# Edge counts of a graph kernel from step columns: sources compared with "at most" and by Sign, then differenced

### What is the reference?

```python
def gat_layer(x, src, dst, W, a_s, a_d, b):
    h = x @ W
    e = leaky_relu((h @ a_s)[src] + (h @ a_d)[dst], 0.2)
    m = segment_max(e, dst)
    p = exp(e - m[dst])
    denom = segment_sum(p, dst)
    return segment_sum((p / (denom[dst] + 1e-16))[:, None] * h[src], dst) + b
```

### What was edited?

The source tiles become step columns. In even slots VectorE writes 2 x (node <= source), in odd slots ScalarE writes sign(source + 0.5 - node); the difference of neighbouring columns of either is 2 at the source and 0 elsewhere. The counts are then half the difference of neighbouring columns of the product: ScalarE copies the block's PSUM to `row1`, VectorE subtracts, and the factor one half is put into a later copy of ScalarE. The targets of all four slots of a group are made by one VectorE comparison, into one of two halves of `hot_dst`. ScalarE's squares and their semaphore are gone.

```diff
@@ -203,12 +203,11 @@
 
         count_room = flat(count_src)[0:EP]
         at_least = count_room[:, 0:NT * ET // 2].bitcast(BF16).rearrange("p (b t) -> p b t", b=NT)
-        hot_src, hot_dst = (count_room[:, c:c + EG * n // 2].bitcast(BF16).rearrange("p (s n) -> p s n", s=EG)
-                            for c, n in ((NT * ET, NP), (NT * ET + EG * NP // 2, P)))
+        hot_src = count_room[:, NT * ET:NT * ET + EG * NP // 2].bitcast(BF16).rearrange("p (s n) -> p s n", s=EG)
+        hot_dst = count_room[:, NT * ET + EG * NP // 2:NT * ET + EG * (NP // 2 + P)].bitcast(BF16).rearrange("p (s n) -> p s n", n=P)
 
         unused = [k_exp[:, 0, 0:N], k_exp[:, 1, 0:N], q_T[:, 0, 0:N], q_T[:, 1, 0:N], row1[:, 0:N]]
-        squares = count_room[:, NT * ET + EG * (NP + P) // 2:][:, 0:P].bitcast(BF16).rearrange("p (u n) -> p u n", u=2)
-        minus_dst = count_room[:, NT * ET + EG * (NP + P) // 2 + P:][:, 0:ET]
+        above_src = count_room[:, NT * ET + EG * (NP // 2 + P):][:, 0:ET]
         gat_pre = prob[:, 0:KD, :]
         xn_tok = gat_out[:, :, 0:D]
         zero_x = prob2[:, 0, 0:D]
...
@@ -561,9 +560,7 @@
             act.activation(gat_in[:, 1, :], gps[:, 0:NP], ACT.Copy).then_inc(S["normT_act"], 2)
 
             turn_no = act.alloc_register("act_hot_turn")
-            pair_no = act.alloc_register("act_hot_pair")
             act.reg_mov(turn_no, 0)
-            act.reg_mov(pair_no, 0)
 
             def count_block(b):
 
@@ -574,23 +571,19 @@
                 with act.Fori(first, last) as g:
                     for u in range(2):
                         c = bass.ds(g * EG + 2 * u + 1, 1)
-                        act.activation(squares[:, u, :], iota[0:EP, P * b:P * (b + 1)], ACT.Square, bias=minus_dst[:, c])\
-                            .then_inc(S["squared"], 1)
-                    for u in range(2):
-
                         act.reg_add(turn_no, turn_no, 2)
-                        act.reg_add(pair_no, pair_no, 1)
-                        free, now = act.snap(turn_no), act.snap(pair_no)
-                        act.wait_ge(S["hot_free"], free)
-                        act.wait_ge(S["squared"], now)
-                        act.activation(hot_dst[:, 2 * u + 1, :], squares[:, u, :], ACT.Relu, scale=-1.0, bias=ones[0:EP, 0:1])\
+                        act.wait_ge(S["hot_free"], act.snap(turn_no))
+                        act.activation(hot_src[:, 2 * u + 1, :], iota[0:EP, :], ACT.Sign, scale=-1.0, bias=above_src[:, c])\
                             .then_inc(S["hot_act"], 1)
-                    act.wait_ge(S["hot_act"], now)
+                act.wait_ge(S["count_filled"], b + 1)
+                if b:
+                    act.wait_ge(S["counted"], b)
+                act.activation(row1[:], gps[:, 0:NP], ACT.Copy).then_inc(S["count_kept"], 1)
 
             def counts_turned():
                 for l in range(NT):
                     act.wait_ge(S["countT_filled"], l + 1)
-                    act.activation(count_src[:, l, :], count_bank(l), ACT.Copy).then_inc(S["countT_kept"], 1)
+                    act.activation(count_src[:, l, :], count_bank(l), ACT.Copy, scale=0.5).then_inc(S["countT_kept"], 1)
 
             def gat_rows(l):
                 for i in range(NT):
@@ -832,7 +825,8 @@
             link(dve.tensor_copy(edge_f[:], edge_i[:]))
             for b in range(NT):
                 dve.tensor_scalar(at_least[:, b, :], edge_f[:, 1, :], float(P * b), None, ALU.is_ge).then_inc(S["at_least_ready"], 1)
-            dve.tensor_scalar(minus_dst, edge_f[:, 1, :], -1.0, None, ALU.mult)
+            dve.tensor_scalar(above_src, edge_f[:, 0, :], 0.5, None, ALU.add)
+            dve.memset(count_dst[:, :, NP - 1:NP], 0.0)
 
             def normalise_first(dst, r, n):
 
@@ -872,25 +866,31 @@
 
             turn_no = dve.alloc_register("dve_hot_turn")
             dve.reg_mov(turn_no, 0)
+            half_no = dve.alloc_register("dve_hot_half")
+            dve.reg_mov(half_no, 0)
 
             def count_block(b):
                 first = dve.value_load(span_i[0:1, 0, b:b + 1], min_val=0, max_val=EGN - 1)
                 last = dve.value_load(span_i[0:1, 1, b:b + 1], min_val=1, max_val=EGN)
                 with dve.Fori(first, last) as g:
-                    for s in range(EG):
+                    dve.reg_alu(half_no, half_no, EG, ALU.bitwise_xor)
+                    half = dve.snap(half_no, min_val=0, max_val=EG)
+                    for s in range(0, EG, 2):
 
                         dve.reg_add(turn_no, turn_no, 1)
                         dve.wait_ge(S["hot_free"], dve.snap(turn_no))
-                        c = bass.ds(g * EG + s, 1)
-                        if s % 2 == 0:
-                            dve.tensor_scalar(hot_dst[:, s, :], iota[0:EP, P * b:P * (b + 1)], edge_f[:, 1, c],
-                                              None, ALU.is_equal)
-                        dve.tensor_scalar(hot_src[:, s, :], iota[0:EP, :], edge_f[:, 0, c], None, ALU.is_equal)\
+                        dve.reg_add(turn_no, turn_no, 1)
+                        if s == 0:
+                            dve.tensor_tensor(hot_dst[:, bass.ds(half, EG), :],
+                                              iota[0:EP, None, P * b:P * (b + 1)].broadcast_to([EP, EG, P]),
+                                              edge_f[:, 1, bass.ds(g * EG, EG)][:, :, None].broadcast_to([EP, EG, P]), ALU.is_equal)
+                        dve.tensor_scalar(hot_src[:, s, :], iota[0:EP, :], edge_f[:, 0, bass.ds(g * EG + s, 1)], 2.0, ALU.is_le, ALU.mult)\
                            .then_inc(S["hot_ready"], 1)
                 score_weights(b)
-                dve.wait_ge(S["count_filled"], b + 1)
-                dve.tensor_copy(count_dst[:, b, :], gps[:, 0:NP])
-                dve.tensor_scalar(no_edge[:, b, :], gps[:, 0:NP], 0.0, NOEDGE, ALU.is_equal, ALU.mult).then_inc(S["count_kept"], 1)
+                dve.wait_ge(S["count_kept"], b + 1)
+                dve.tensor_tensor(count_dst[:, b, 0:NP - 1], row1[:, 0:NP - 1], row1[:, 1:NP], ALU.subtract).then_inc(S["counted"], 1)
+                dve.wait_ge(S["counted"], b + 1)
+                dve.tensor_scalar(no_edge[:, b, :], count_dst[:, b, :], 0.0, NOEDGE, ALU.is_equal, ALU.mult)
 
 
             score_jobs = [(l, n, k) for l in range(GAT) for n in range(2) for k in range(KD)]
@@ -1371,10 +1371,10 @@
             pe.sem_inc(S["hot_free"], EG)
 
 
-            turn_no = pe.alloc_register("pe_hot_turn")
             pair_no = pe.alloc_register("pe_hot_pair")
-            pe.reg_mov(turn_no, 0)
+            half_no = pe.alloc_register("pe_hot_half")
             pe.reg_mov(pair_no, 0)
+            pe.reg_mov(half_no, 0)
 
             def count_block(b):
                 first = pe.value_load(span_i[0:1, 0, b:b + 1], min_val=0, max_val=EGN - 1)
@@ -1384,17 +1384,16 @@
                 for c, w in ((0, 512), (512, P)):
                     pe.matmul(gps[:, c:c + w], zero_b[:, 0:P], zero_b[:, 0:w], start=True, stop=False, skip_group_check=True)
                 with pe.Fori(first, last) as g:
+                    pe.reg_alu(half_no, half_no, EG, ALU.bitwise_xor)
+                    half = pe.snap(half_no, min_val=0, max_val=EG)
                     for s in range(EG):
-                        pe.reg_add(turn_no, turn_no, 1)
-                        ready = pe.snap(turn_no)
-                        if s % 2:
+                        if s % 2 == 0:
                             pe.reg_add(pair_no, pair_no, 1)
-                            by_act = pe.snap(pair_no)
-                        pe.wait_ge(S["hot_ready"], ready)
-                        if s % 2:
-                            pe.wait_ge(S["hot_act"], by_act)
+                            pe.wait_ge(S["hot_ready"], pe.snap(pair_no))
+                        else:
+                            pe.wait_ge(S["hot_act"], pe.snap(pair_no))
                         for c, w in ((0, 512), (512, P)):
-                            ins = pe.matmul(gps[:, c:c + w], hot_dst[:, s, :], hot_src[:, s, c:c + w],
+                            ins = pe.matmul(gps[:, c:c + w], hot_dst[:, bass.ds(half + s, 1), :][:, 0, :], hot_src[:, s, c:c + w],
                                             start=False, stop=False, skip_group_check=True)
                         ins.then_inc(S["hot_free"], 1)
                 for c, w in ((0, 512), (512, P)):
```

More of the change, by code:

```diff
@@ L292, in build @@
                  "ffw_loaded0 ffw_loaded1 small_loaded var_ready rstd_ready norm_ready normT_filled normT_dve normT_act "
-                 "at_least_ready block_counts counts_taken span_ready hot_ready squared hot_act hot_free count_filled count_kept "
+                 "at_least_ready block_counts counts_taken span_ready hot_ready hot_act hot_free count_filled count_kept counted "
                  "countT_filled countT_kept gatw_ready h_filled h_kept srow_filled max_done shift_ready r1_filled r2_filled "
```

### What does the profiler show before the change?

The page is one execution under the profiler, slowest core; times in us unless marked ns, Lnnn a source line. Parts: engine busy times, 40 slices in busy tenths (PEclk is TensorE's granted clock), DMA queues, the critical chain, the costliest instruction groups (busy, mean ns, idle before and its releaser), DMA issues.

```text
span 916.8 us, 13713 instructions
## 1 busy us (share of the span) xinstructions
PE 782.3 (85%) x4221; PEld 575.5 (63%) x4221; DVE 482.3 (53%) x1290; ACT 296.0 (32%) x609; POOL 133.8 (15%) x119
## 2 busy tenths in 40 slices
PE   5777788998999899989989899496899798869990
PEld 3333346786678667855768799366575354668880
DVE  4888873336444534450252222368659996623335
ACT  1466544413341334213012222001149580113320
POOL 4000001010101010104040000410008400510004
PEclk9999999999999999999999999899999799989995
DMA  9900001000300030021215543420002000196612
GB/s 347 368 11 0 0 5 42 1 0 1 138 1 1 0 139 1 1 73 65 92 58 196 201 187 124 135 96 0 1 1 93 0 1 1 53 336 221 218 36 85
DMA packets 31157, 76.24 MB, mean 83 GB/s; under 512 B 2937, under 2 KB 21506, under 8 KB 27138
## 3 DMA queue, kind: packets, MB, share of 16 engines
q1 hardware_dynamic: 29186, 70.34, 21.3%
q0 software_dynamic: 1920, 5.25, 1.8%
HBM read 60.52 MB, written 15.06 MB: 82 GB/s over the span
## 4 chain that ended last, share of the span: by engine, by line
PE 62%; DVE 18%; POOL 5%; issue 5%; DMA 4%; ACT 4%; DVEq 2%; SPq 1%; ACTq 0%; POOLq 0%
PE mps L1319 33%; PE gps L1638 8%; PE gps L1319 6%; PE mps L1730 3%; PE mps L1331 3%; PE gps L1397 3%; POOL expert_in L498 2%; PE gps L1361 2%; DVE arena L931 2%; DMA ff_w<-in_moe_w 2%; DVE arena L1190 2%; PE mps L1343 1%; DVE graph L888 1%; DVE arena L935 1%; POOL graph L506 1%
## 5 line engine op out<-in xcount | busy, mean ns | idle before, releaser
L1319 PE MATMUL mps<-q_T,ff_w 128*128 128x128 f32 x800 | 97.9, 280 | 10.2 <-issue 10.1
L1319 PEld LDWEIGHTS mps<-q_T,ff_w 128*128 128x128 f32 x800 | 95.4, 195 | 16.1 <-issue 14.9
L1638 PE MATMUL gps<-ff_w,att_T 128*128 128x256 f32 x400 | 92.7, 381 | 0.1
L931 DVE TENSOR_TENSOR arena<-arena 128x640 f32<-128x640 f32 x55 | 52.2, 961 | 72.9 <-ACT arena L619 62.3
L1319 PE MATMUL mps<-normed_T,ff_w 128*128 128x512 f32 (+1 forms) x288 | 82.3, 441 | 3.4 <-DVE normed_T L818 2.7
L1319 PE MATMUL mps<-ff_w,arena 128*128 128x256 f32 x360 | 79.0, 381 | 4.3 <-ACT arena L554 4.3
L1638 PEld LDWEIGHTS gps<-ff_w,att_T 128*128 128x128 f32 x400 | 73.5, 191 | 8.8 <-ACT att_T L721 0.3
L1319 PEld LDWEIGHTS mps<-ff_w,arena 128*128 128x128 f32 x360 | 68.1, 190 | 14.2 <-ACT arena L554 5.3
L1397 PE MATMUL gps<-graph 128*128 128x512 bf16 x352 | 64.1, 308 | 13.9 <-DVE graph L888 7.6
L419 POOL TENSOR_SCALAR var_eps<-mv 128x5 f32<-128x5 f32 x14 | 3.8, 268 | 462.5 <-DVE mv L803 458.5
L1152 DVE TENSOR_SCALAR att_T<-mps,moe_b 128x128 f32<-128x128 f32 x100 | 32.5, 348 | 73.5 <-PE mps L1319 73.4
(11 more groups left out here) (315 smaller groups left out, 1197.9 us busy)
## 6 DMA issues: line engine op xcount, KB each, us to landing
ff_w<-in_moe_w SPq DMA_DIRECT2D x16, 1024.0 KB, 6.9
ff_w<-in_moe_w SPq DMA_DIRECT2D x32, 512.0 KB, 5.2
ff_w<-in_ff_w SPq DMA_DIRECT2D x8, 1024.0 KB, 10.9
expert_out<-arena SPq DMA_DIRECT2D x36, 128.0 KB, 1.7
mix_w<-in_mix_w SPq DMA_DIRECT2D x4, 1024.0 KB, 4.9
expert_in<-arena SPq DMA_DIRECT2D x1, 3456.0 KB, 25.3
expert_out<-arena SPq DMA_DIRECT2D x1, 3456.0 KB, 30.3
graph<-expert_in SPq DMA_DIRECT2D x1, 2432.0 KB, 10.3
```

What stands on the lines that cost most here:

```text
L931: dve.tensor_tensor(p1[:, i, :], p1[:, i, :], p2(i), ALU.max).then_inc(S["prob2_taken"], 1)
L1319: ins = pe.matmul(out[:, c:c + w], lhsT, rhs[:, c:c + w], start=(n == 0), stop=(n == len(pairs) - 1))
L1638: ins = pe.matmul(gps[:, 512:512 + D], hid_chunk[:, j, :], wd[:, j, :], start=(j == 0), stop=(j == J - 1))
```

### How long did it take before?

| what | value |
|---|---|
| time, median of 3 runs | 920.4 us (919.99 to 923.69) |
| the profiled execution | 918.48 us, span 916.8 us |
| busy: TensorE, VectorE, ScalarE | 85%, 53%, 32% of the span |
| count matmuls (L1397), all 352 | 64.1 us busy |
| source tiles on VectorE (L888), 176 | 59.7 us busy |
| clock granted to TensorE, mean | 0.965 of full speed |

### What happened to the run time?

Change in run time: +1.3%.

The changed kernel takes 934.53 us (median; 932.92 to 936.51) where the kernel before takes 920.52: a ratio of 1.0127, 95% interval 1.0094 to 1.0161. It is slower by about 12 to 14 us.

What follows compares the result with a forecast made beforehand. VectorE was taken as the limit before, a ring of about 1.5 us after: 0.12 us x 44 groups, about 5 to 6 us, less 2 to 3 us for block ends, about 4 us saved: 916.5 us, range 908 to 922.

Steps and rivals of the forecast that it cites:

- A gain of 4 us: Whole kernel: 5 to 6 us saved in the counting loop, less 2 to 3 us for longer block ends.
- VectorE is relieved, to 1.28 us of work a group: Counting loop: one 512-element comparison, 0.60 us, plus two source tiles, 0.68 us, are VectorE's work a group.
- The ring of about 1.5 us: Counting loop: comparison 0.60, source tile 0.38, slot 0's matmuls about 0.4, handovers 0.1 us; new group 1.5 to 1.55 us.
- The forecast's 0.1 us for handovers: Counting loop: handovers between engines were put at 0.1 us in the ring of about 1.5 us.
- In block 0, where a little more was to be won: Block 0 of the counting loop: some more saving than elsewhere, since handovers make groups longer there; no size given.
- ScalarE's Signs at 1.42 us a group: Counting loop: two Signs of 640 elements, at the 0.71 us spacing of biased activations of that size.
- Longer block ends, 0.4 to 0.7 us each: End of each of five blocks: copy, subtraction, comparison and two handovers replace 1.63 us; 2 to 3 us more in all.
- The strongest way to the other side: Slower, chance 0.15: comparison well under the assumed rate, Signs not overlapping; groups of 1.75 us, longer ends, about 927 us.

### Why was the prediction wrong?

A gain of 4 us was forecast, and the kernel became 1.27% slower. The main cause is that the comparison that makes a group's targets, with its address work, stands inside a ring. VectorE may make the targets of a group only when TensorE has used slot 0 of the group before, and TensorE waits for the source tile that VectorE makes after them: 1.86 us a turn, against 1.65 for a group before. With the comparison moved ahead of that wait, groups took 1.66 to 1.68 us and the kernel 1.0048 of the time before instead of 1.0127, so about 7 of the 12 us are this ring (36 groups at 0.19 us are 7 us). The rest fits the longer block ends and the lower clock behind them.

- *VectorE is relieved, to 1.28 us of work a group.* Right: it became about 1.3, and VectorE's busy time fell by 15 us. It did not matter, because it then waits 26.2 us for TensorE.
- *The ring of about 1.5 us: comparison, source tile, slot 0's matmuls, handovers.* This step failed, by its size. The mechanism was right and named. Its operations were sized well: the comparison 0.60 forecast and 0.61 measured, the source tile 0.38 and 0.38. The failed term is the way between the two engines: 0.5 us for slot 0's matmuls with both handovers, 0.87 measured. The forecast's 0.1 us for handovers left out what the register addresses bring: between wait and work TensorE now has a register instruction where it had none, and VectorE two where it had one, about 60 to 80 ns each. With TensorE's one taken out of the ring it turned in 1.765 us; with VectorE's out too the comparison started 0.48 us after slot 0's matmul instead of 0.71. So some 0.33 of the 0.37 us are address work. The ring came out 0.36 us over the forecast's 1.5; times 44 groups that is 16 of the 18 us between 916.5 and 934.5. In block 0, where a little more was to be won, groups took 1.86 us before and after.
- *ScalarE's Signs at 1.42 us a group.* Too low: 0.71 us was the spacing of other activations of that width. A pair takes 1.55 us. The Trainium skill (*ScalarE: Activation LUTs*, section *What ACT_TABLE_LOAD costs*) gives an activation with a bias read through a pointer 280 ns and 0.833 ns an element, less 93 ns for one behind another; an estimate by it is 813 ns for one of 640 elements and 1.53 us for a pair. The trace agrees: 821 ns and 1.55 us. So the loop had at most 0.1 us a group to win, even with the ring as forecast, and no variant came under 1.65 on average.
- *Longer block ends, 0.4 to 0.7 us each.* Right: 0.53 us. The forecast put nothing on what follows. In the pauses behind the blocks, now longer, TensorE stands idle, and behind blocks 1 and 2 its clock falls to the lower level, where it had stayed full in the traced execution of before. With this block end alone added to the kernel before, the clock fell there too in the traced execution, and the time rose by 0.27% (0.00 to 0.54). With zero matmuls in the pauses of the changed kernel the clock stayed full and the ratio went from 1.0127 to 1.0078.
- *The strongest way to the other side* was given as 927 us, by a slow comparison and Signs that do not overlap, at 1.75 us a group. The comparison was not slow and a pair of Signs took 1.55 us; the handovers did it, and the clock.

The handovers cannot simply be made short, either. With all address work moved ahead of the waits, to the head of a group, the kernel still took 1.0095 of the time before: every other group was 1.97 us long, since TensorE came to that head only behind its last slot, which waits for a Sign, and then had about 1 us of loop branch and address work before the next group's first matmul.

What stays open: with step columns and separate target tiles the groups of blocks 1 to 3 ran at 1.65 us, those of block 4 at 1.77, and the kernel at 1.0044 of before. Its block ends explain 0.27% and block 4 about 0.1%; the rest lies inside the intervals. How often the clock falls behind the blocks, in the kernel before and in the changed one, one trace of each cannot say.

### What carries over to other kernels?

Before a part of the work is moved between engines, write down every ring of single buffers (consumer frees, producer refills, consumer starts) with its handovers, and see whether the busiest engine or the ring sets the loop; fusing small operations into one large one ahead of the first tile lengthens the ring even where it shortens the engine. Where an operand's address comes from a register, look at which instruction carries the wait: address work behind it is paid on every turn. It can be done ahead of the wait, but that helps only where the engine has time to spare there; at the head of a group that the engine reaches late it is paid all the same. A block end that lets TensorE idle half a microsecond longer can cost more than that half microsecond, so look at the granted clock of the stretch behind it.

### What did the runs show of the hardware?

A register instruction between a wait and the work cost time on each turn: it took 64 ns (median) on TensorE's weight queue, and the ring shrank by 0.095 us without it. A pause of 2.96 us instead of 2.42 us before the twenty matmuls behind block 2 went with a granted clock of 0.50 in 100 to 104 us, 4.61 us for them instead of 2.47; 2.35 us of zero matmuls in the pause went with a clock of 1.00 there, and 2.47 us for the twenty. With all addresses worked out at the head of a group, 1.03 us passed on TensorE's queue from the weight load of a group's last slot to the first of the next, 0.22 us of it the loop's branch.
